# Unread products of the identity in three breaks of TensorE, in a graph network on one core

## The diff under test

A helper multiplies columns 0 to 111 of the identity by the identity and writes the result into columns 400 to 511 of a PSUM bank, which nothing reads. It is called with 12 products behind sum 0, with 9 behind sum 1 and its last transposes, and with 13 in the gates' chunk 6, ahead of the transposes there. Two of the calls come with a wait: the first for the next to last result of sum 0 (which the first chunk of sum 1 waits for as well), the third for the read of bank 7 by VectorE (bu_made).

```diff
+IDLE_AT = 400
...
+            def keep_running(b, n):
+
+                for _ in range(n):
+                    mm(bank[b][:, IDLE_AT:512], ident[:, :], ident[:, 0:512 - IDLE_AT], start=True, stop=True)
...
             for c in range(NC):
                 sum_chunk(0, c // 2, c % 2, corner_turned, looking=True)
+            pe.wait_ge(s["sum_kept"], NC - 1)
+            keep_running(0, 12)
             def tiles_again():
...
             for k in (5, 6):
                 node_group(0, k, "y_made", NC)
+            keep_running(0, 9)
             def back_in_sum(c):
...
                     if c in (2, 3, 4, 6, 7):
                         k = (2, 3, 4, 6, 7).index(c)
+                        if c == 6:
+                            pe.wait_ge(s["bu_made"], 1)
+                            keep_running(7, 13)
                         node_group(1, k, "gate_y", chunks_for[k])
```

## The program it belongs to

```python
x = _layernorm(x + _L0_gnn_ref(x, L0_gnn_W1, L0_gnn_b1, L0_gnn_W2, L0_gnn_b2, edge_index), axis=-1)
x = _layernorm(x + _L1_gnn_ref(x, src, dst, ...), axis=-1)
x = _layernorm(x + _L2_gnn_ref(x, edge_index, edge_attr_64, ...), axis=-1)
x = _layernorm(x + _L3_gnn_ref(x, src, dst, ...), axis=-1)
...
# L0: two graph convolutions; each one scales x @ W, sums it over the neighbours, and adds a bias
msg = h[row] * norm[:, None]
out = jax.ops.segment_sum(msg, col, num_segments=n)
# L1: mean over the neighbours in both directions, then a GRU cell
r = jax.nn.sigmoid(i_r + h_r)
z = jax.nn.sigmoid(i_z + h_z)
n = jnp.tanh(i_n + r * h_n)
return (1.0 - z) * n + z * h
# L2: sum of the edges' features, three dense layers; L3: two layers of x @ Ws + mean(neighbours) @ Wn + b
```

## Baseline

| what | value |
|---|---|
| median of 3 runs | 809.48 us (809.37 to 810.81) |
| profiled execution, its own time | 809.25 us |
| profiled execution, span | 807.2 us |
| PE busy | 710.7 us (88%) |
| DVE busy | 580.3 us (72%) |
| ACT busy | 331.4 us (41%) |
| chain that ended last | PE 73%, DVE 11%, issue 5%, SPq 5%, ACT 3%, DMA 2% |

### Profiler output for the unedited kernel

One profiled execution on the slowest core, in us unless ns is written; L12 is line 12 of the kernel. 1 busy time (PEld: TensorE's weight loads), 2 busy tenths in 40 slices (PEclk: granted clock), 3 DMA queues, 4 the chain that ended last, 5 costly groups with the idle time before them and its releaser, 6 DMA issues.

```text
span 807.2 us, 18491 instructions
## 1 busy us (share of the span) xinstructions
PE 710.7 (88%) x7630; PEld 636.1 (79%) x7630; DVE 580.3 (72%) x878; ACT 331.4 (41%) x594; POOL 25.5 (3%) x44
## 2 busy tenths in 40 slices
PE   4477767888889999899979999979979999999994
PEld 2367767888879999899979996545549997799994
DVE  6999999999876877777777774766576543145654
ACT  0365555656653323422473323464343233332243
POOL 4600000000000000000000000000000000000000
PEclk9867899999979999999999999999999999999997
DMA  4455677777530000000000000000000000000001
GB/s 103 134 145 149 183 216 215 193 213 197 130 86 11 1 1 2 0 1 1 1 23 1 1 1 2 1 13 1 0 26 1 0 0 1 1 1 1 1 26 55
DMA packets 48320, 43.14 MB, mean 53 GB/s; under 512 B 25989, under 2 KB 30759, under 8 KB 48167
## 3 DMA queue, kind: packets, MB, share of 16 engines
q1 hardware_dynamic: 35660, 39.80, 17.8%
q10 hardware_dynamic: 11932, 0.81, 1.0%
q0 software_dynamic: 640, 1.29, 0.6%
HBM read 39.08 MB, written 2.00 MB: 51 GB/s over the span
## 4 chain that ended last, share of the span: by engine, by line
PE 73%; DVE 11%; issue 5%; SPq 5%; ACT 3%; DMA 2%; ACTq 0%; DVEq 0%
PE bank L1879 21%; PE bank L1880 21%; PE bank L1794 3%; PE bank L2110 3%; PE bank L1810 2%; DVE early L1153 2%; PE bank L2035 2%; PE bank L1798 2%; SPq L595 2%; PE bank L2118 2%; PE bank L1941 1%; DVE early L1158 1%; PE bank L2163 1%; PE bank L2162 1%; SPq L587 1%
## 5 line engine op out<-in xcount | busy, mean ns | idle before, releaser
L1879 PE MATMUL bank<-stage,f_hi 125*128 125x392 f32 x1000 | 350.7, 351 | 8.5 <-issue 5.1
L1880 PE MATMUL bank<-stage,f_lo 125*128 125x392 f32 x1000 | 343.8, 344 | 0.0
L1236 DVE CAST stage<-counts 125x2352 fp32r<-125x2352 uint8 x120 | 164.4, 1380 | 81.5 <-PE bank L1880 81.3
L1879 PEld LDWEIGHTS bank<-stage,f_hi 125*128 125x128 f32 x1000 | 191.0, 191 | 11.3 <-issue 7.3
L858 ACT ACTIVATE stage<-counts 125x1568 fp32r<-125x1568 uint8 x80 | 108.1, 1351 | 207.2 <-PE bank L1880 206.2
L1880 PEld LDWEIGHTS bank<-stage,f_lo 125*128 125x128 f32 x1000 | 190.8, 191 | 0.6
L1794 PE MATMUL bank<-early 128*128 128x125 bf16 x625 | 74.1, 236 | 32.1 <-issue 24.8
L814 ACT ACTIVATE counts<-bank 125x500 uint8<-125x500 f32 (+1 forms) x157 | 80.7, 597 | 42.2 <-PE bank L1798 39.3
L1794 PEld LDWEIGHTS bank<-early 128*128 128x128 bf16 x625 | 66.5, 108 | 35.1 <-issue 35.0
L1153 DVE TENSOR_TENSOR early<-tmp 128x5000 bf16<-128x5000 bf16 (+1 forms) x32 | 86.6, 2705 | 0.0
L1798 PE MATMUL bank<-early 128*128 128x75 bf16 x625 | 73.4, 214 | 1.5 <-issue 1.5
(11 more groups left out here) (256 smaller groups left out, 834.5 us busy)
## 6 DMA issues: line engine op xcount, KB each, us to landing
wb<-in_edge_attr SPq DMA_DIRECT2D x95, 256.0 KB, 3.2
rowb<-in_edge_attr SPq DMA_DIRECT2D x30, 256.0 KB, 3.1
wa<-in_x SPq DMA_DIRECT2D x12, 125.0 KB
out<-wl SPq DMA_DIRECT2D x6, 250.0 KB
tmp<-in_dst SPq DMA_DIRECT2D x63, 4.0 KB, 3.0
tmp<-in_dst ACTq DMA_DIRECT2D x62, 4.0 KB, 2.9
eaT<-eaT SPq DMA_DIRECT2D x1, 784.0 KB, 6.2
wb<-in_L_gnn_w_ih SPq DMA_DIRECT2D x1, 384.0 KB, 3.4
```

Source lines behind the costliest of these rows:

```text
L1236: nc.vector.tensor_copy(set_buffer(u, m), counts[:, SETS[u][0]:sum(SETS[u]), chunk(pair * 2 + off)]).then_inc(s["set_d_ready"], 1)
L1879: mm(bank[h][:, 0:CH], f_hi[:, first + k, :], rhs[:, k, :], start=(first + k == 0), stop=False)
L1880: last = mm(bank[h][:, 0:CH], f_lo[:, first + k, :], rhs[:, k, :], start=False, stop=(first + k == HI - 1))
```

## Expected

The prediction took TensorE, slowed by its low clock after pauses, as the chain's main engine in sums and gates. Gains of 1.0, zero, 0.7 and 0.4 us sum to 2.1 us, giving 807.4 us, range 805.0 to 809.6 us.

## Timing with the edit

Change in run time: -0.27%.

| what | before | after |
|---|---|---|
| median, 22 runs each | 810.01 us (807.30 to 813.16) | 808.55 us (804.92 to 810.67) |
| ratio after to before, 95% interval | | 0.9973 (0.9962 to 0.9985) |
| profiled execution, its own time | 809.25 us | 809.37 us |
| profiled execution, span | 807.2 us | 807.2 us |
| PE busy | 710.7 us (88%) | 714.7 us (89%) |

The kernel is faster by 0.27%, about 2.2 us (the two medians alone lie 1.5 us apart). The two profiled executions have the same span all the same: in the one of after, sum 0 began 2.2 us later, in a part of the kernel that the change doesn't touch. So the traces are compared stage by stage, not by their spans.

A forecast was written before the change was run, and what follows sets the result against it.

The forecast's parts named there:

- the third break: In the gates' seventh chunk: a full clock there is worth 1.7 us, four chances in ten, counted as 0.7 us.
- The products were to cost nothing: In all three breaks: 12, 9 and 13 products take 1.2, 0.9 and 1.3 us of 2.8, 2.1 and 3.5 us.
- The price of one: One product of 112 columns: estimated at 0.10 us, from transposes of 128 columns at 0.115 us each.
- the first break: Behind sum 0: a clock that stays up saves about 1.5 us of path, two chances in three, counted as 1.0 us.
- a vague 0.4 us: Sum 1's own short pauses, met at another moment, may save or bring back one 1.6 us stretch; counted as 0.4 us gain.
- The second break: Behind sum 1: whatever TensorE gains waits for ScalarE's chain, whose cast ends at 421.3 us; worth about zero.
- 2.2 us was to stay idle: In the gates' break of 3.5 us: about 2.2 us left idle despite 13 products, so the clock may fall all the same.

## Looking back

### Why the prediction was right

The forecast was 807.4 us from 809.48, a gain of 0.26%; measured was 0.27% (0.15 to 0.38%). The main cause of the gain is the one forecast: TensorE's clock no longer falls to its lower level, 1.2 GHz, behind the first and the third break. In single executions, filling the first takes the stage of sum 1 (the second sum) from 86.81 to 83.89 us, and filling the third takes that of the gates from 44.43 to 42.93 us; where the two kernels ran beside each other, the granted clock was 0.957 in the mean of 12 executions with the change and 0.950 in that of 29 without it. Point by point:

- The products were to cost nothing. Right: with the breaks filled, sum 1 takes 83.85 to 83.89 us, and 83.88 in an execution that had the break empty and, by chance, no low clock. The price of one was wrong, though: it was taken from transposes, 0.10 us, and a 32-bit product makes two passes, 0.22 us. That the breaks still held them is because 12, 9 and 13 take 2.65, 2.0 and 2.85 us of 2.85, 2.2 and 3.65. With twice as many, sum 1 and the gates grew by 2.3 and 1.8 us, and the kernel became slower than before (1.0016, 1.0003 to 1.0030).
- A low clock behind the first break was to cost about 1.5 us, and filling the break to help two times in three. The cost was 1.46 us, and the low clock was there in three of four traces without the call. What the forecast had only as a vague 0.4 us is that the pause in the next chunk had its low clock in these same three traces, so the stage was 2.9 us longer (86.8 against 83.9 us). In the other eleven traces that second low clock was there once, with the doubled products, which had shifted everything (two of the eleven fill that pause). The share of executions rests on four traces. By them the first call alone would save 2.2 us, less 1.3 for the entry (0.6 of pause and 0.43 times 1.65, see the last point): 0.9 us, a ratio of 0.9989. It measured 0.9998 (0.9984 to 1.0012), which neither confirms that nor rules it out, and its mean granted clock was 0.951 against 0.949 beside it, less than one stretch of 3.4 us saved. So the size of its part isn't settled.
- The second break was to be worth zero. Right, or nearly: sum 2 takes 83.61 us with a low clock of 3.4 us and without one, 83.64 us with 18 products in the break, and only where the low clock lasted 6.8 us up to 0.6 more. ScalarE's cast ends the wait. The change without this call measured 0.9964 (0.9948 to 0.9980).
- The third break was to be worth 1.7 us, four times in ten. The size was right: 1.5 us between two traces (the third call alone took the gates from 44.43 to 42.93 us), 1.35 to 1.7 us over three, when each one's pause ahead of the gates is taken off. The chance was far too low: with the call no low clock followed in ten traces of ten, without it one did in four of four. The step that failed is the price of a product: 2.2 us was to stay idle, and 0.8 did. Whether 2.2 us would have brought the clock down is doubtful: with half the products 2.1 us did stay idle, and in the one trace of it the clock stayed up.
- Not foreseen: the 84 added instructions make the pause between sum 2 and the gates 2.4 us in place of 1.5, 0.9 us on the path, and in three of seven traces with a pause of 2.0 us or more a low clock at the start of the gates, which costs 1.6 to 1.7 us (in none of seven with 1.35 to 1.73 us). The code behind the branch comes later: in all fourteen traces TensorE starts 1.6 to 2.0 us after the last block of code has landed, though that it waits for this block is inferred. Moving the code with 21 short products behind sum 1, and none in the other breaks, gave a pause of 2.6 us; 21 more such products beside the change brought it back to 1.67.

So the likely sum is an estimate from these rows: 0.75 (three in four) times 2.9, and 1.5, less 0.9 and less 0.43 (three in seven) times 1.65, which is 2.1 us; 2.2 was measured. The kind of gain was foreseen, but that its total fits is in part luck, as two errors cancel: the third break was held for less than it is worth, and the entry's cost was missing. With the same breaks filled by 11 products of 384 columns, 28 instructions ahead of the gates, the pause was 1.35 us and the ratio 0.9959 (0.9944 to 0.9974), the best measured, though the intervals overlap with the change's.

### What to carry to other kernels

A break in front of work that bounds the path costs more than its own length when the clock falls behind it: read the granted clock and the passes per us behind each long pause, check by the chain whether TensorE ends that stage at all, and fill only those breaks, with few wide products, so that the stage itself doesn't move. Count the instructions as well: added code can delay a later branch, so read the chain of waits behind branches that the change didn't touch, where "issue" stands for time in which no data are missing. The wait's own row can mislead: it named a result that had been there for 0.84 us. Where the low clock comes and goes between executions, one trace each shows the price of it but not how often it is paid; the mean granted clock of every execution says more (0.950 before, 0.957 with the change), and spans of single executions can be equal while the medians differ.

### What the runs showed of the hardware that was not expected

- The clock fell from 1.00 to 0.5 while TensorE was busy without a gap: in a row of 42 passes of 8 columns each, PE was busy 1.50 of 1.50 us at 1.00 and 5.00 of 5.00 us at 0.50, and the clock rose only 4.9 us after the sum had started again. With the 18 passes of 112 columns that stand at the same place in the change it was 1.00 throughout.
- Narrow passes are no cheaper for their width: at full clock a pass of 8 columns took 0.11 us, as one of 112 did; each has a weight load of its own. A pass of 384 columns took 0.32 us, so wide ones fill a break with a third of the instructions.
- The pause at a branch depended on how many instructions stand ahead of it: 1.35 to 1.73 us with 0 to 36 or 168, 2.04 to 2.60 us with 44 to 84, and the same to 0.01 us in two executions of one kernel. In all fourteen traces it ended 1.61 to 1.95 us behind the landing of the last block of code, and 0.66 us or more after the data were there.
- Pauses of 1.8 us were followed by a low clock in some executions, and one of 2.85 us was not in another.
